# Multiplying u by B on TensorE, by tokens, with diagonal matrices made on GpSimd

## What was changed

`ub_tok` and the operations that filled it on GpSimd (`times_b`) and ScalarE (`times_b_last`) are gone. GpSimd makes, for each state, four 128x128 diagonal matrices with B of the tokens of each tile on the diagonal, in one operation over 128x512 (identity times B, both broadcast), into a ring of 4. TensorE then multiplies: the stationary operand is the tile of `u_tok`, the moving one the diagonal matrix, so that the result is u*B with the channels on partitions. It is written to the same banks as the transposes were, in the same number of instructions of the program. The first diagonal is made before GpSimd's second pair of prefix products, and ScalarE makes the exponentials of states 2 and 3 ahead of its wait for B.

```diff
-    TOKS = 3
+    DIAGS = 4
...
-        ub_tok = sb("ub_tok", [P, TOKS, TT, D])
+
+        b_diag = sb("b_diag", [P, DIAGS, TT, P])
...
-        def tiles_of_act(n):
-
-            return 2 if n == 1 else 0 if n % 4 == 1 else 1
...
-            def times_b(n):
-                if n - TOKS >= 1:
-                    pool.wait_ge(ub_turned, HALVES * (n - TOKS))
-                for tt in range(TT - tiles_of_act(n)):
-                    ins = nc.gpsimd.tensor_scalar(ub_tok_slot(n)[:, tt], u_tok[:, tt], bc_tok[:, tt, n:n + 1], 0.0,
-                                                  ALU.mult, ALU.add)
-                ins.then_inc(ub_pool, 1)
+            def fill_diag(n):
+                if n - DIAGS >= 1:
+                    pool.wait_ge(ub_turned, HALVES * (n - DIAGS))
+                nc.gpsimd.tensor_tensor(diag_slot(n), ident.unsqueeze(1).broadcast_to([P, TT, P]),
+                                        bc_tok[:, :, n:n + 1].broadcast_to([P, TT, P]), ALU.mult
+                                        ).then_inc(diag_made, 1)
...
+            pool.wait_ge(consts_loaded, 16)
+            pool.wait_ge(bc_ready, 1)
+            fill_diag(1)
             for h in range(HALVES):
                 times_u(1, h)
-            pool.wait_ge(bc_ready, 1)
-            pool.wait_ge(u_tok_ready, PAIRS)
-            times_b(1)
             for n in range(2, STATE):
-                times_b(n)
+                fill_diag(n)
                 if n < LAST:
                     times_u_halves(n)
...
-            def times_b_last(n):
-                if tiles_of_act(n) == 0:
-                    return
-                if n - TOKS >= 1:
-                    act.wait_ge(ub_turned, HALVES * (n - TOKS))
-                for tt in range(TT - tiles_of_act(n), TT):
-                    ins = nc.scalar.activation(ub_tok_slot(n)[:, tt], u_tok[:, tt], ACT.Identity,
-                                               scale=bc_tok[:, tt, n:n + 1])
-                ins.then_inc(ub_act, 1)
...
-            act.wait_ge(u_tok_ready, PAIRS)
+            for n in (2, 3):
+                for h in range(HALVES):
+                    exponentials(n, h)
             act.wait_ge(bc_ready, 1)
-            times_b_last(1)
-            for h in range(HALVES):
-                exponentials(2, h)
-            times_b_last(2)
-            for h in range(HALVES):
-                exponentials(3, h)
-            times_b_last(3)
...
-                    times_b_last(n + 3)
...
-                pe.wait_ge(ub_pool, n)
-                pe.wait_ge(ub_act, acts_up_to(n))
+                pe.wait_ge(diag_made, n)
+                pe.wait_ge(u_tok_ready, PAIRS)
 
                 pe.wait_ge(scanned, i - RING + 1)
                 for tt in range(TT):
-                    ins = nc.tensor.transpose(ub_ps(i)[:, tt * P:(tt + 1) * P],
-                                              ub_tok_slot(n)[:, tt, h * P:(h + 1) * P], ident[:])
+                    ins = nc.tensor.matmul(ub_ps(i)[:, tt * P:(tt + 1) * P], u_tok[:, tt, h * P:(h + 1) * P],
+                                           diag_slot(n)[:, tt], start=True, stop=True)
```

More of the change, by code:

```diff
@@ L194, in build_program @@
         ub_first = sem("ub_first")
-        ub_pool = sem("ub_pool")
-        ub_act = sem("ub_act")
+        diag_made = sem("diag_made")
         ub_turned = sem("ub_turned")
@@ L249, in hist_slot, with diag_slot @@
             return hist[:, n % HIST]
-        def ub_tok_slot(n):
-            return ub_tok[:, n % TOKS]
-        def tiles_of_act(n):
-            return 2 if n == 1 else 0 if n % 4 == 1 else 1
-        acts_up_to = lambda n: sum(tiles_of_act(k) > 0 for k in range(1, n + 1))
+        def diag_slot(n):
+            return b_diag[:, n % DIAGS]
         s0, s_lo, s_res, s_all, s_q, s_inv, ns_hi, ns_lo, s_neg = (sc[:, i:i + 1] for i in range(9))
```

## The computation

```python
delta = softplus(einsum('bld,ed->ble', xc, Wd) + bd)
Bm = einsum('bld,nd->bln', xc, Wb)
Cm = einsum('bld,nd->bln', xc, Wc)
A = -exp(log_a)                                   # 256 channels x 16 states
def step(h, inputs):
    dt, bt, ct, xt_ = inputs
    decay = exp(A[None] * dt[:, :, None])
    inp = dt[:, :, None] * xt_[:, :, None] * bt[:, None, :]     # u * B, with u = dt * xt_
    h = decay * h + inp
    y = einsum('bdn,bn->bd', h, ct)
    return (h, y)
...
gate = sigmoid(einsum('bld,ed->ble', x, Wg) + bg)
return einsum('bld,ed->ble', y * gate, Wo) + bo
```

## Where the time went without the edit

| | |
|---|---|
| time, median of 3 runs | 105.57 us |
| the profiled execution's own time | 105.14 us |
| its span (slowest core, 5) | 103.3 us |
| spans of the 8 cores | 101.9 to 103.3 us |
| busy TensorE (PE) | 90.7 us, 88% of the span |
| busy VectorE (DVE) | 87.6 us, 85% |
| busy ScalarE (ACT) | 81.9 us, 79% |
| busy GpSimd (POOL) | 80.3 us, 78% |
| busy weight loads (PEld) | 70.0 us, 68% |

### Its profile

How to read it: one execution, slowest core, us unless ns; L and a number is a source line. 1 busy time by engine, 2 the same in 40 slices (tenths; PEclk the granted TensorE clock), 3 DMA queues, 4 the chain that set the end, 5 groups by cost and what they waited for, 6 DMA issues and landing times.

```text
span 103.3 us, 2411 instructions; the slowest of 8 cores (101.9 to 103.3 us)
## 1 busy us (share of the span) xinstructions
PE 90.7 (88%) x588; PEld 70.0 (68%) x588; DVE 87.6 (85%) x162; ACT 81.9 (79%) x145; POOL 80.3 (78%) x111
## 2 busy tenths in 40 slices
PE   3994869989999999489889999999999998999790
PEld 1341536334899448269779999889999876888560
DVE  0247787999996999999999989999999989995771
ACT  0511995749999999999999999999999999948000
POOL 3032486883799999999999999999999999962800
PEclk9999999999976999999999999999999999999999
DMA  0969700000000000000000000000000000000005
GB/s 10 193 150 327 266 29 3 0 3 3 6 0 0 0 0 0 0 0 6 3 0 0 3 6 0 0 0 0 6 3 0 0 0 3 6 0 0 0 0 203
DMA packets 1948, 3.18 MB, mean 31 GB/s; under 512 B 256, under 2 KB 640, under 8 KB 1936
## 3 DMA queue, kind: packets, MB, share of 16 engines
q1 hardware_dynamic: 1488, 2.39, 8.6%
q10 hardware_dynamic: 448, 0.65, 2.3%
HBM read 2.51 MB, written 0.52 MB: 29 GB/s over the span
## 4 chain that ended last, share of the span: by engine, by line
PE 42%; POOL 21%; issue 14%; DMA 7%; ACT 6%; DVE 6%; ACTq 1%; POOLq 0%; DVEq 0%
PE banks L827 10%; PE banks L862 10%; PE banks L872 9%; POOL exps L339 9%; DMA consts_sb<-consts 7%; POOL ub_tok L345 7%; PE banks L799 4%; PE banks L881 4%; PE banks L850 3%; DVE banks L602 2%; POOL u L369 2%; POOL exps L334 2%; POOL q_val L376 2%; DVE acc L583 1%; ACTq L407 1%
## 5 line engine op out<-in xcount | busy, mean ns | idle before, releaser
L663 DVE TENSOR_TENSOR_SCAN hist<-exps,h,banks 128x512 f32<-128x512 f32 (+1 forms) x32 | 38.2, 1235 | 0.5 <-PE banks L827 0.3
L448 ACT ACTIVATE exps<-steps,a_col 128x1024 f32<-128x1024 f32 x32 | 35.7, 1200 | 0.0
L339 POOL TENSOR_TENSOR exps<-exps,u 128x1024 f32<-128x1024 f32 x13 | 30.7, 2365 | 0.3 <-ACT exps L448 0.2
L456 ACT ACTIVATE hc_tok<-banks,bc_tok 128x256 f32<-128x256 f32 x60 | 24.3, 532 | 1.9 <-PE banks L862 1.8
L345 POOL TENSOR_SCALAR ub_tok<-u_tok,bc_tok 128x256 f32<-128x256 f32 x47 | 21.6, 473 | 0.0
L647 DVE SCALAR_TENSOR_TENSOR exps<-exps,banks 128x512 f32<-128x512 f32 x32 | 20.6, 679 | 1.1 <-POOL exps L339 0.8
L827 PE MATMUL banks<-consts_sb,ub_tok 128*128 128x128 f32 x120 | 17.5, 276 | 2.8 <-POOL ub_tok L345 1.3
L827 PEld LDWEIGHTS banks<-consts_sb,ub_tok 128*128 128x128 f32 x120 | 13.0, 141 | 5.7 <-issue 5.5
L862 PE MATMUL banks<-consts_sb,hist 128*128 128x128 f32 x120 | 16.3, 274 | 0.3
L872 PE MATMUL banks<-consts_sb,hc_tok 128*128 128x128 f32 x120 | 15.6, 273 | 0.3 <-ACT hc_tok L456 0.3
L862 PEld LDWEIGHTS banks<-consts_sb,hist 128*128 128x128 f32 x120 | 13.5, 141 | 1.7 <-issue 0.9
(11 more groups left out here) (105 smaller groups left out, 119.6 us busy)
## 6 DMA issues: line engine op xcount, KB each, us to landing
x_tok<-x SPq DMA_DIRECT2D x2, 128.0 KB, 3.0
x_tok<-x ACTq DMA_DIRECT2D x2, 128.0 KB, 4.8
x_tok<-x SPq DMA_DIRECT2D x1, 256.0 KB, 6.4
kern_sb<-kern SPq DMA_DIRECT2D x1, 256.0 KB, 7.7
x_tok<-x ACTq DMA_DIRECT2D x1, 256.0 KB, 8.2
WdT<-wd_t SPq DMA_DIRECT2D x1, 256.0 KB, 8.2
WgT<-wg_t SPq DMA_DIRECT2D x1, 256.0 KB, 8.6
bias_sb<-bias SPq DMA_DIRECT2D x1, 256.0 KB, 8.8
```

The lines of the kernel that those rows point to most:

```text
L339: nc.gpsimd.tensor_tensor(eu, eu, u[:, PREFIX], ALU.mult).then_inc(eu_ready, HALVES)
L448: nc.scalar.activation(slot(n)[:, h], steps[:, h], ACT.Exp, scale=a_col[:, h, n:n + 1]).then_inc(exps_ready, 1)
L456: ins = nc.scalar.activation(hc_tok[:, n % 2, tt], hT_ps[:, tt], ACT.Identity, scale=bc_tok[:, tt, STATE + n:STATE + n + 1])
L663: nc.vector.tensor_tensor_scan(hist_slot(n)[:, h, tok], slot(n)[:, h, MAIN, tok], ub_ps(i)[:, tok], start, ALU.mult, ALU.add).then_inc(sca ...
```

## A guess before measuring

GpSimd binds up to about 54 us, then TensorE. Late states and the last u*B add 4.5 us, the first five states 0 to 0.9, small waits perhaps 0.5: about +5.4, so 111.0 us, range 108.6 to 113.6.

## On the chip

Run time went up by 6.6%.

The kernel became slower: 113.34 us median, inside the stated range. The ratio to the kernel before is 1.066, with a 95% interval of 1.0625 to 1.0691, which on 105.6 us is a time of about 112.5 us, or 7 us more. The median lies above that because it counts two runs in which some cores ran at a lower TensorE clock; here and in the experiments the medians count such runs and the ratios leave them out.

What follows compares the result with a forecast made beforehand.

Steps and rivals of the forecast that it cites:

- the first five states: Start of the loop: GpSimd's gain of 0.1 to 0.6 us a state, taken back by TensorE's products; counted 0 to +0.9 us.
- behind them: Loop from 57.47 us to the last u*B: nine states and three linear parts, 37.9 us instead of about 34.2 us.
- the last u*B: End of the loop: the last state's products on TensorE were to add 0.87 us.
- small waits: Between the half states of the loop: waits were to add perhaps 0.5 us.
- The cost of one product: TensorE: a 128-column diagonal product about 218 ns, scaled from the linear layer's 256-column matmuls; eight a state 1.74 us.
- TensorE's state: TensorE's work of one state: 1.74 + 0.87 + 0.44 + 0.87 = 3.92 us, and 0.87 more in iterations with linear.
- The base that it was compared with: Kernel before, from 57.47 us to the last state's u*B at about 91.0: taken as about 34.2 us.
- ScalarE's and GpSimd's relief: ScalarE loses 7 us of work, none on the path; GpSimd's early gain is taken back by TensorE's first product.

## Afterwards

### Why the prediction was right, and which terms were off

**The direction and the size.** Forecast were 5.4 us more, by the cost of ordinary f32 products in place of transposes on an engine that already sets the pace; measured were 7 us (105.6 to about 112.5 us; the median of all runs after is 113.34 us). The cause is the one forecast. On a chip where the kernel before took 105.86 us, the changed kernel with transposes in place of the products, and all else of the change kept, took 103.95 us; the kernel before with ordinary products in place of its transposes, and nothing else of the change, took 113.1 us, and its loop (from the first u*B on TensorE to the end of the last) lasted 60.6 us as the changed kernel's does, where before it was 53.3 to 54.4 us. So the products account for the whole loss, and the rest of the change alone would gain about 2% (ratio 0.981).

The forecast total was 1.6 us short, and it was partly by luck that it was not further off, as errors of both signs met in it. On the profiled cores the loop grew by 7.3 us in place of 5.4: 1.6 in place of 0 to 0.9 in the first five states, 5.2 in place of 3.7 behind them, 0.5 in place of 0.87 for the last u*B, and nothing in place of 0.5 for small waits. The paragraphs below take these terms one by one.

**The cost of one product.** The prediction scaled it from a group of ordinary products in the profile before: two matmuls of 256 columns in 0.87 us, so 218 ns for 128 columns. Measured: the eight products of a state in 1.79 us, 223 ns a product, against 109 ns for a transpose. The method is the thing to keep: the price of an operation that the kernel does not have yet was read from another one of the same type and form in the same trace. By the Trainium skill, page "FP8 and Floating Point Precision", section "TensorE Precision Notes", true FP32 goes through the array in four passes; the trace agrees in that a product of 256 columns took 435 ns at the full clock, 4.1 cycles of 2.4 GHz for each column. In the records, a product of 128 columns is two where a transpose is one.

**TensorE's state: 3.92 us forecast, 3.97 us measured.** The sum of the pieces on the chain (u*B, the sums, B spread, states turned) was the right way to the new period, because from the sixth u*B on TensorE has no idle time at all: 40.30 us busy of 40.30. Nine states and three parts of the linear layer took 38.3 us (59.31 to 97.63) on every core, where 37.9 us were forecast.

**The base that it was compared with was too long.** The prediction gave the same stretch before 34.2 us and, in the same sentence, an end at about 91.0 us, which by its own start at 57.47 us would be 33.5 us. The piece of the chain at 91.25 us, which it took for the last state's u*B, is only the second half of that state's transposes; the first half began at 90.42 us. From start to start it is 33.1 us (57.30 to 90.42). On this core the base is mis-sized by 1.1 us, the largest part of the miss in the late loop: the growth is 5.2 us there in place of 3.7 us, and 0.4 us of the difference is the period. By luck 34.2 us is what four other cores took for the same stretch (34.2 to 34.3 us on cores 0, 2, 4 and 6; the growth is 4.1 us there), but the prediction had no row of them. The last u*B itself added 0.5 us and not 0.87, since it had stood with a gap between its halves before. The 0.5 us allowed for small waits hid a part of the error.

**The first five states.** GpSimd was on the chain there before, so the prediction set its relief against TensorE's new work and counted 0 to 0.9 us. Measured: 18.8 us before, 18.9 us in the changed kernel with transposes, 20.4 us with the products, also when only these five states had products. So the relief of GpSimd gave nothing there, the products cost 1.6 us, and this is the step of the prediction that was off the most beyond its own bounds. The likely reason why the relief gave nothing is VectorE: before, it was busy for 18.80 of 18.80 us on the profiled core, like GpSimd and ScalarE, and in the changed kernel with transposes it was still busy for 18.68 of 18.68 us on cores 6 and 7, whose clock was 1.00 in the whole stretch. No run made VectorE's work shorter, so this is read from the loads and not shown by an experiment. An engine that stands on the chain, with a second one as full beside it, promises little when it is relieved. TensorE in turn had at least 2.8 us of gaps in the stretch (16.04 us busy of 18.80), which took only a part of the new work.

**ScalarE's and GpSimd's relief, taken as worthless.** That holds for the changed kernel: the kernel that kept all their old work beside the products had the same loop to 0.1 us. It doesn't hold in general: with transposes in place of the products, the rest of the change shortens the later states by 1.2 us (34.6 to 33.4 us) on the profiled cores and by up to 2.4 us on others. So the prediction's reading that TensorE alone bound the later states, as the chain ran on it almost without a gap, went too far. TensorE's own pieces in nine states and three linear parts, 9 x 3.05 + 3 x 0.87, are 30.1 us, and the stretch took 33.1 to 34.3 us. It did no harm to the forecast, which compared the new sum with the measured stretch and not with 30.1 us.

**Gaps as a reserve.** The products are 13.8 us of new work for TensorE (15 states, 1.79 in place of 0.87 us each), and the loop grew by 7.3 us, so about 6.5 us went into time in which TensorE had waited. With products for one half of the channels only, 6.9 us of new work, the loop was 2.8 us longer than with none, and the other half added 5.8 us. The first half is cheaper, as more of it goes into gaps, but it isn't free.

### What to carry to other kernels

Moving an elementwise scaling into TensorE by way of a diagonal matrix is not free when the instruction that carries it was an f32 transpose: it became an ordinary f32 product and cost 223 in place of 109 ns for a 128x128 tile, and on an engine that was busy for 49.3 of 53.4 us the loop grew by 7.3 us. Before relieving two engines at the expense of a third, write down what each has to do in one iteration and take the longest. Here TensorE's 3.05 us a state became 3.97 us. With the four linear parts of 0.87 us spread over 14 states, that is 3.30 and 4.22 us, and the loop had run at 3.70 us a state (51.9 us for 14 states, 38.56 to 90.42); so everything saved elsewhere turned into waiting. To test such a change cheaply, swap only the form of the instruction in the old kernel; that one edit gave the whole loss.

### What the runs showed of the hardware

A narrow f32 product is not much cheaper than one of 128 columns. The products with 16 columns stand in the chain of the changed kernel as

```profile
28.59 1.77 PE banks L762 x16
```

which is 111 ns a record (eight products, two records each), and the products with 128 columns took 112 ns a record (1.79 us for 16). The load of the stationary operand, 128x128 in both, is the likely floor, as it is the part that both have alike; by that reading fewer columns would have saved nothing here. It was not tried apart. By the Trainium skill, page "TensorE: Matmul & The Clock Gate", section "LDWEIGHTS (loading the stationary operand)", a load takes its number of columns divided by 1.2 in ns, by which an estimate for 128 columns is 107 ns; the 111 ns a record are near it.

GpSimd's operation that makes four diagonals, with two broadcast operands, took 1064 ns in the mean for 128x512, where its product of two full tensors of the same size took 1274 ns in the same kernel. The prediction had taken 1.3 us for it.

A loop made almost only of transposes held the full clock: in the changed kernel with transposes in place of its products the granted clock was 1.00 from 56.8 to 90.2 us, with TensorE busy for 32.35 of 33.40 us, all of it transposes but for three parts of the linear layer of 0.87 us each; the last 12 us of it (77.98 to 90.15) had none of these. By the Trainium skill, page "TensorE: Matmul & The Clock Gate", section "Part 4: PE-mode transpose", transposes do not bring the clock to its upper level, since they don't count as busy in the same way. The trace differs, and the measurement decides: the upper level held through them, and on the same core it also came back while TensorE ran only transposes. There the granted clock was 0.50 (1.2 GHz) from 43.2 to 46.7 us, after TensorE had waited 0.55 and 0.91 us for VectorE, and 1.00 (2.4 GHz) from 46.7 us on, with nothing but transposes on TensorE from 38.0 to 55.3 us. It ran eight of them in 1.71 us at the lower level and in 0.87 us at the upper one:

```profile
44.15 1.71 PE banks L838 x8
45.86 1.32 PE banks L803 x8
47.18 0.87 PE banks L848 x8
```
